# A two-layer graph network on one core: the second layer's index work on VectorE moved behind the last block's transposed low part

**Profile.** One profiled execution on the slowest core, in us unless ns is written; L12 is line 12 of the kernel. 1 busy time (PEld: TensorE's weight loads), 2 busy tenths in 40 slices (PEclk: granted clock), 3 DMA queues, 4 the chain that ended last, 5 costly groups with the idle time before them and its releaser, 6 DMA issues.

```text
span 754.0 us, 11248 instructions
## 1 busy us (share of the span) xinstructions
PE 614.8 (82%) x3730; PEld 412.0 (55%) x3730; DVE 520.1 (69%) x991; ACT 260.5 (35%) x608; POOL 417.4 (55%) x421
## 2 busy tenths in 40 slices
PE   0379879977879899999898766759879887999975
PEld 0267665545556566666664423426647655766654
DVE  7998886899577777787668224565466585675784
ACT  4886531042555444433422101113302302332243
POOL 0400017778675766777671067776667676766610
PEclk9989999869999999999999857669989998999999
DMA  8335117767677778667762657766556666656610
GB/s 213 106 119 159 55 42 249 250 203 227 210 236 247 247 236 270 214 201 216 223 199 84 206 175 271 236 196 175 160 169 200 176 179 198 171 162 183 178 35 28
DMA packets 52104, 137.70 MB, mean 183 GB/s; under 512 B 9508, under 2 KB 9883, under 8 KB 52047
## 3 DMA queue, kind: packets, MB, share of 16 engines
q0 software_dynamic: 29440, 96.49, 42.5%
q1 hardware_dynamic: 22606, 40.49, 16.9%
HBM read 121.59 MB, written 15.36 MB: 182 GB/s over the span
## 4 chain that ended last, share of the span: by engine, by line
PE 62%; DVE 12%; issue 10%; ACT 5%; DMA 5%; another core or an unknown queue 2%; POOL 1%; SPq 1%; DVEq 1%; POOLq 0%; ACTq 0%
PE mm L1241 27%; PE pair L1241 21%; PE perm_ps L1241 11%; DVE ACC L902 3%; PE degree_ps L1241 2%; DMA XA<-in_x_dram 2%; DMA rows<-message_table,gidx 1%; DMA raw<-in_L_gnn_rel_W_dram 1%; ACT paid L481 1%; ACT raw L473 1%; ACT H L500 1%; DVE msg_out L1146 1%; POOL rows L448 1%; DVE stats L912 1%
## 5 line engine op out<-in xcount | busy, mean ns | idle before, releaser
L448 POOL DMA_INDIRECT rows<-beta_table,gidx x184 | 196.8, 1070 | 155.0 <-DVEq L865 71.1
L1241 PE MATMUL pair<-rows,onehot 128*125 128x512 f16 x736 | 216.7, 419 | 53.4 <-issue 29.2
L448 POOL DMA_INDIRECT rows<-message_table,gidx x184 | 187.5, 1019 | 108.0 <-issue 41.6
L902 DVE TENSOR_TENSOR ACC<-ACC,pair 125x512 f32 x184 | 126.1, 685 | 143.1 <-PE pair L1241 82.5
L1241 PEld LDWEIGHTS pair<-rows,onehot 128*125 128x125 f16 x736 | 98.2, 148 | 124.2 <-issue 77.8
L1241 PE MATMUL mm<-REL_W,ACC 128*125 128x512 f16 x480 | 121.6, 393 | 7.6 <-DVE ACC L1133 5.3
L481 ACT ACTIVATE paid<-tileh,pay 125x96 f16<-125x96 f16 x240 | 67.9, 361 | 106.5 <-DVE tileh L845 72.6
L1241 PEld LDWEIGHTS mm<-REL_W,ACC 128*125 128x125 f16 x480 | 66.6, 141 | 49.2 <-issue 8.8
L1241 PE MATMUL perm_ps<-paid,plain 125*128 125x192 f16 x680 | 68.5, 258 | 16.8 <-ACT paid L481 10.6
L1241 PEld LDWEIGHTS perm_ps<-paid,plain 125*128 125x128 f16 x680 | 61.2, 103 | 26.1 <-issue 13.9
L1241 PE MATMUL mm<-xT,W_P 128*128 128x125 f16 (+1 forms) x672 | 62.2, 247 | 12.5 <-DVE xT L1224 10.6
(11 more groups left out here) (201 smaller groups left out, 718.6 us busy)
## 6 DMA issues: line engine op xcount, KB each, us to landing
message_table<-msg_out SPq DMA_DIRECT2D x40, 224.0 KB
raw<-in_L_gnn_rel_W_dram SPq DMA_DIRECT2D x8, 1024.0 KB
raw<-in_L_gnn_W_dram SPq DMA_DIRECT2D x8, 1024.0 KB
rows<-beta_table,gidx POOLq DMA_INDIRECT x184
rows<-message_table,gidx POOLq DMA_INDIRECT x184
XA<-in_x_dram SPq DMA_DIRECT2D x2, 1120.0 KB
beta_table<-beta_out SPq DMA_DIRECT2D x10, 224.0 KB
out_dram<-ob SPq DMA_DIRECT2D x10, 224.0 KB
```

Source lines behind the costliest of these rows:

```text
L448: nc.gpsimd.indirect_dma_start(rows[:, n % RING, :], None, tables[l], bass.IndirectOffsetOnAxis(gidx[:, l, t:t + 1], 0)).then_inc(row_in[n ...
L902: V.tensor_tensor(a, a, pair[n % 2][0:BR, :].unsqueeze(1), ALU.add).then_inc(added, 1)
L1241: return nc.tensor.matmul(*a, **k)
```

**Starting point.**

- time, median of 3 runs: 757.71 us (755.27 to 762.72)
- profiled execution, its own time: 755.86 us
- its span: 754.0 us
- TensorE busy: 614.8 us, 82%
- VectorE busy: 520.1 us, 69%
- GpSimd busy: 417.4 us, 55%
- ScalarE busy: 260.5 us, 35%
- mean granted TensorE clock: 0.921

**Task.**

```python
edge_index = jnp.stack([src, dst])
h = jnp.maximum(_layernorm(x, axis=-1), 0.0)
x = x + _L0_gnn_ref(h, L0_gnn_wc, L0_gnn_wn, L0_gnn_bias, edge_index)
h = jnp.maximum(_layernorm(x, axis=-1), 0.0)
x = x + _L1_gnn_ref(h, edge_index, edge_type_4, ...)

# layer 0: alpha + mean over the edges of a source of beta[dst]
alpha, beta = x @ wc, x @ wn
gamma = segment_sum(beta[dst], src) / counts[:, None]
return alpha + gamma + bias

# layer 1: four relations, a mean over the edges of a destination, norm, feed-forward of 1024, norm
msg = (einsum('nd,rdf->nrf', x, rel_W) + rel_b)[src, edge_type]
agg = segment_sum(msg, dst) / jnp.maximum(deg, 1.0)[:, None]
x1 = layer_norm(x + x @ self_W + self_b + agg, ln1_w, ln1_b)
out = layer_norm(x1 + gelu(x1 @ W1 + b1) @ W2 + b2, ln2_w, ln2_b)
```

**Change tried.** It moves VectorE work of layer 0's tail within the step loop. `lists(1)` and `seg_reps(1)` go from step 93 to 98, the first two `onehots(1, ...)` from 94 to 99, and `pair_slots(1)` from 93 to 100. Nothing is added or removed, and no other engine's program differs.

```diff
-    LISTS_C = NP + 1
+    LISTS_C = NP + 6
...
-                if i == NP + 1:
+                if i == LISTS_C + 2:
                     pair_slots(1)
```

**Outcome.** Change in run time: -0.56%.

The changed kernel takes 753.16 us (median of 12 runs, 750.16 to 756.39); the kernel before, timed beside it in 12 runs, has a median of 758.23 us; the three runs that the forecast's level was taken from are among these. One of the 12 took 1205.87 us and is not in the ratio (the median of the other 11 is 758.06 us). The ratio, changed to before, is 0.9944 with a 95% interval of 0.9922 to 0.9967, which is 4.2 us (2.5 to 5.9). The profiled execution took 750.82 us, its span is 749.0 us where 754.0 stood before.

The account below looks back on a forecast made before the run. VectorE's index work at the layer seam delays block 9's low part, so TensorE pauses and its clock halves. Pause 3.48 + clock 3.05 = 6.5 us off gives 749.3 or 751.2 by run level; forecast 750.3 us, range 746.5 to 755.

Parts of the forecast that it names:

- the likeliest band: Whole kernel: the 6.5 us gain with 0.5 either way and the level of the runs; chance 0.58.
- Steps 1 and 2: Seam before block 9: TensorE's pause practically goes, 3.48 us; its clock stays at full rate, 3.05 us.
- The level: Whole kernel: 749.3 us from the profiled execution, 751.2 from the median of three runs; the middle, 750.3, was forecast.
- Step 3: Index work fills VectorE's idle hole; block 9's first low half is 3.5 us late, 0.3 us to spare, costing nothing.
- Step 4: Layer 1's gathers and matmuls: the moved results are all made by 420.4, 12 us ahead of need.
- Step 5: SP's queue: vector and W1 loads come closer ahead of the last store; bounds 0 and 2.1 us lost, 0 taken.
- The sign named for it: End of the seam: a last store taking over 2.5 us to land would show step 5 wrong.
- the bound by 226 GB/s: SP's queue: at this rate loads end at 429.6, the last store at 430.7 instead of 428.6, 2.1 us lost.
- The rival of the last store: Last store waits behind the loads, or VectorE's lateness costs 1 us more; gain 4.4 to 5.5 us; chance 0.14.
- The rival on the clock: Block 9's relations: the clock gives back less than 3.05 us, gain 5.0 to 3.5 us, 751.8 to 753.3; chance 0.13.
- The rival of layer 1: Layer 1's start: clock recovers later, 2.3 us per 20 us stretch; five stretches give 761.8 us; chance 0.05.

Follow-up runs that it names:

- the filled hole: Changed kernel with four extra unused one-hot operations on VectorE between the segments and the real one-hots; ratio to the kernel before 0.9973.
- the second trace: The changed kernel run again without edits, in another group; ratio to the kernel before 0.9941.
- the third: Changed kernel with one extra unused power operation on GpSimd between the last landed store and layer 1's first gather; ratio to the kernel before 0.9967.
- the one with W1 late: Kernel before with only the load of W1's first half issued behind the last message's stores; ratio to the kernel before 1.0005.
- the ratios with W1 late: Changed kernel with W1's first half loaded behind the last message's stores, timed three times; ratios to the kernel before 0.9937, 0.9898 and 0.9955.

**Why the prediction was right, and its step that was not.**

The forecast was 750.3 us, 746.5 to 755.0, from a gain of 6.5 us; measured are 753.16 us and a gain of 4.2 us (2.5 to 5.9). The class, within 1%, and the range held; the size was about a half too large, and 6.5 lies outside the interval of the ratio. The class alone says little, as it covers every gain up to 7.6 us, and 753.16 lies above the likeliest band of 748.5 to 752, in the part of the range that the rivals were to cover. Of the 2.9 us between forecast and result, about half is the level of the kernel before and half the size of the gain.

- **Steps 1 and 2** (pause 3.48, clock 3.05) held to a tenth: 6.5 us from the transposes to the last relation's end. The experiments split them: removing 1.12 us of work took 1.03 us off the pause, and filling the pause alone brought the first gather 2.97 us forward.
- **The level.** The middle between 749.3 and 751.2 was built on a before of 757.71 and 755.86. The kernel before timed beside it had 758.06 (without the one long run), so that with this median as base the sum would have said 751.6, and the measured gain of the medians is 4.9 us.
- **Step 3** had 0.3 us to spare, and there was more. The first low half ended at 421.86 + 0.75 = 422.61, and the fourth relation started at 423.35: 0.7 us. The index work took 5.28 us where I had 5.5, and the relations started within 0.05 us of what was worked out. That the bank is what the hole is bounded by was right; the filled hole shows it.
- **Step 4** held: the first gathered pair found everything ready.
- **Step 5 was wrong in its size**, not in its mechanism. I took 0 and kept 2.1 us as the bound; it was 1.37 us in the profiled execution (3.19 - 1.82), 1.98 in the second trace (3.80 - 1.82) and 0.11 in the third (1.93 - 1.82). The sign named for it, a last store of over 2.5 us, came in two of the three. I had let 3.1 MB run at 270 GB/s from 415.8 on. The table of DMA issues of the changed kernel shows how the vectors went:

```profile
LN2B<-in_L_gnn_ln_b_dram SPq DMA_DIRECT2D x1, 256.0 KB, 6.6
```

  The fifth vector, issued at 419.38, landed at 426.0, and W1 behind it at about 428.5, where ScalarE's wait for it ended. By volume the sum was nearly right: it ended at 427.3, which is 429.0 on this trace's scale, and the rows show 411 and 396 GB/s from 425 to 429. The wrong inference was "the last store, issued at about 426.2 to 426.8 and 1.8 us long, hides it". The store did not hide what was ahead of it: it was issued at 428.0 to 428.5, while the rows still show 396 GB/s, and landed at 431.72, 2.7 us after 429.0. Starting the store's length at the end of the volume would have given 427.3 + 1.8 = 429.1, half a microsecond lost, and the bound by 226 GB/s gave 2.1; the three traces lie between 0.1 and 2.0. The other 0.9 us between the 5.1 of this trace and the 4.2 of the ratio are inside the ratio's interval.
- **The Trainium skill's rule**, in DMA: Bandwidth & Descriptors, "Queues, rings and completion order", is that on each engine the descriptors of a ring are consumed in ring order. The traces agree with it in part: 3.19, 3.80 and 1.93 us behind W1, 1.75 to 1.84 us without it; a sharing of the engines would look the same here. The rival of the last store, with 4.4 to 5.5 us gained, is where the seam came out in two traces (5.1 and 4.5); in the third the landing cost next to nothing.
- **The rival on the clock** (less given back) did not come true at the seam: the four relations took 11.44 us. The page TensorE: Matmul & The Clock Gate of the Trainium skill ("What's actually happening") says that the number of slow matmuls varies from run to run. The two traces of the old order, the kernel before and the one with W1 late, had first relations of 5.60 us each (and second ones of 3.05 and 2.89), so hardly any variation showed in these two.
- **The rival of layer 1**: from the first gather to the end, the traces lie between 313.6 us (slot table alone moved) and 319.8 us (W1 late, second trace), whatever was done at the seam. This scatter of 6.2 us is larger than the effect, so single spans decide nothing here; the ratios with W1 late show a loss of about a third on the way to the end, of which layer 1 may have a part.

What stays open: how much of an earlier start layer 1 gives back, why the loads are slower in some executions, and whether loading W1 late is worth in time the 0.1 to 2.0 us that it saves at the landing.

**What to carry to other kernels.**

Look in an engine's queue for work whose result is wanted late and which stands ahead of something another engine waits for now; move it behind, into the hole that the wait left, and check which buffer bounds that hole. The pauses of TensorE of 3.39, 2.36 and 2.10 us were paid nearly twice here, once as idle time and once at the low clock, and the one of 1.16 us only once, so the part of the work that takes the pause from 2.4 to 1.2 us was worth more than the rest. When a chain gets shorter, look at what was over just in time before: here a load that used to be done by then was still in the way of the last store, in two traces out of three. And take such a wait from more than one trace: programs that are the same up to that landing gave 1.93 and 3.80 us for it.

**What the runs showed of the hardware.**

- The clock of TensorE fell to 1.2 GHz within a pause of 3.39 us in dense work, and just behind the end of pauses of 2.36 and 2.10 us (means of 0.90 at 418.0 to 418.5 and 0.95 at 427.0 to 427.5, then 0.50); it did not fall at one of 1.16 us. The price was 3.05, 1.74 and 1.74 us. With matmuls of zeros in the 3.39 us, the relations behind them ran at full rate (2.85 us for the first).
- Stores of 250 KB landed in 1.75 to 1.84 us with W1's load behind them or 11 us and more ahead. With its 1024 KB issued 8.7 us ahead on the same queue they took 1.93, 3.19 and 3.80 us, with 9.5 us 1.83 and 2.37.
- A power operation of GpSimd over 20 columns took 3.54 us, where two over five columns had taken 2.7 us on average in the start of the kernel and those over one column 0.73: its time does not go in proportion to the columns.
